# Gated cross-attention plus an FP4 feed-forward on eight cores: GpSimd makes the low parts of all spread weight pieces, with new orders of engines, pieces and cells

## The chip, the cores and the metric

The kernel runs on the 8 cores of one Trainium2 chip. Each core has TensorE (matrix products and transposes), VectorE (DVE), ScalarE (ACT), GpSimd (POOL), and SyncE (SP), which here issues nearly all DMAs. The metric is the device time of one execution in microseconds, set by the slowest core. Every core does the same work on other rows, and there is no exchange between them.

## The reference

The input is x of 4 x 2048 x 512. A layernorm of x queries a context of 77 keys per batch with 8 heads, and the attention's result, times a tanh gate, is added to x. Then a second layernorm goes through a feed-forward of width 1408 whose three products are taken of numbers that are rounded to a 4-bit grid in blocks of 16:

```python
def fp4_quant_dequant(x):
    xb = x.reshape(shape[:-1] + (shape[-1] // BLOCK, BLOCK))
    scale = jnp.max(jnp.abs(xb), axis=-1, keepdims=True) / 6.0
    ...
    q = _GRID[idx] * jnp.sign(xn) * scale
gate = fp4_linear(x, w_gate)
y = fp4_linear(x, w_up)
h = jax.nn.silu(gate) * y
return fp4_linear(h, w_down)
```

## The kernel before

Each core has 1024 rows: 8 tiles of 128 rows, or 4 pairs of tiles. The hidden width is cut into 6 groups g, five of 256 and one of 128. A **cell** (p, g) is one pair of tiles with one hidden group; CELLS lists the 24 cells in the order in which they are computed. A **piece** (g, kind) is one part of a weight matrix (gate, up or down); PIECES lists the 18 pieces in the order in which they are made.

All five engines follow a table of steps written out by hand (SYNC_STEPS, VECTOR_STEPS, GPSIMD_STEPS, SCALAR_STEPS, TENSOR_STEPS). A step is a letter code and a number, an engine does its steps strictly in that order, and semaphores make it wait for what the step needs. The codes that matter here:

- Attention of tile t, in two halves each: LN, LP and Q make the normed query, QT and QC turn it, SC makes logits, SM their maxima (VectorE), EX the exponentials (ScalarE), PT and PC turn these, PV multiplies by the values, and Y (VectorE) adds the result to x. SC of number n waits for Y of number n - 2.
- The feed-forward's input of tile t: Z, XP and XN (second layernorm), XS (block scales, VectorE), XU (times the inverse scale, GpSimd), XR (codes, ScalarE), XQ (rounding, VectorE), XG (times the scale, GpSimd), XT (turn, TensorE), XH (high part, ScalarE), XL (low part, VectorE).
- Weight piece n: WS (scales, VectorE), WU (GpSimd), WR (ScalarE), WQ (VectorE), WG (GpSimd), and then high and low part. The two first pieces are turned on TensorE (WT, WH, WL). All others are spread by DMA instead: WC makes the high part on ScalarE, and WF the low part, value minus high part. WF is the step this change is about: before, WF2 to WF8 stand in GpSimd's table (L625) and WF9 to WF17 in VectorE's (L875).
- Cell number b: GU2b and GU2b+1 are the gate and up products of its two tiles (12 matmuls each, L1002 to L1004); SI (ScalarE) and HM (VectorE) make h; HS, HU, HR, HQ, HG quantize it like x; HT turns it (L923), HH and HL make its two parts; DN (L1026 to L1028) multiplies by the down piece, and DO adds to the output.
- W with a number (L936) in TensorE's table is that many matmuls of the identity whose result is not used. They stand where TensorE would have nothing else to do.

The high and low parts exist because each product is taken as hi*hi + hi*lo + lo*hi. TensorE waits for a piece's low part before GU or DN (wait_for_weights), and SyncE waits for it before it loads the piece three further on into the same buffer. Before, two semaphores count low parts: w_split for GpSimd's, late_split for VectorE's.

Of the kernel before, what the change touches and what calls it, by code (L numbers as in the profile page):

```python
# [204 lines left out]
LN0 B0 WS0 LN1 SM0 SM1 WS1 LN2 Y0 Y1 SM2 WQ0 Z0 LN3 SM3 LN4 Y2 WQ1 WS2 SM4 WL0 Y3 XS0 WL1 SM5 Y4 Z1 WS3  # L205
SM6 Y5 WL2 XQ0 LN5 SM7 WL3 Z2 XS1 Y6 WQ2 Y7 XQ1 SM8 XL0 SM9 WS4 LN6 Y8 Z3 Y9 SM10 XS2 SM11 WQ3 XL1 XQ2 WS5
Y10 Y11 SM12 Z4 LN7 XS3 SM13 Z5 XL2 XS4 HM0 XQ3 Y12 WS6 HM1 HS0 WQ4 XQ4 HM2 XS5 XL3 HQ0 Y13 HM3 SM14 HS1
Z6 WQ5 XQ5 HM4 XL4 WS7 HM5 HQ1 SM15 HL0 XL5 XS6 HS2 HL1 HM6 WS8 HQ2 HM7 HS3 Y14 XQ6 Y15 Z7 WQ6 HL2 HM8 HQ3
HM9 HS4 XS7 DO0 WS9 XQ7 XL6 HQ4 HL3 HM10 DO1 WQ7 HM11 XL7 HS5 WS10 HQ5 DO2 HM12 HM13 HS6 WQ8 HQ6 HM14 HM15
HS7 HL4 DO3 WS11 HL5 HQ7 WQ9 HM16 WS12 HM17 HS8 WQ10 HL6 HM18 HQ8 WF9 HM19 DO4 HL7 HS9 WF10 WS13 HQ9 DO5  # L210
HM20 HM21 WQ11 HS10 WS14 HL8 HM22 HQ10 HM23 WF11 WQ12 HS11 DO6 WS15 HM24 HQ11 WF12 HM25 WQ13 HS12 HL9 WQ14
HM26 WF13 DO7 HM27 HS13 WS16 HQ12 HL10 HL11 WF14 HM28 HQ13 DO8 HM29 HS14 WQ15 HM30 WS17 HQ14 HM31 HL12
HL13 DO9 HM32 HL14 HM33 HS15 WQ16 WF15 DO10 HQ15 HS16 DO11 HM34 HQ16 HM35 WQ17 HL15 HS17 DO12 HQ17 HM36
# [8 lines left out]
HU3 XP7 WG6 HG3 XU7 HU4 WU7 XG7 HG4 WF6 WG7 HU5 WU8 WF7 HU6 HG5 WU9 WG8 HU7 HG6 HG7 WG9 WU10 WF8 HU8 WG10
HG8 WU11 HU9 HG9 WG11 HU10 WU12 HG10 WU13 WG12 HU11 HG11 WG13 WU14 HU12 WG14 WU15 HU13 HG12 HG13 WG15 HU14
HG14 WU16 HU15 HG15 HU16 WU17 WG16 HG16 HU17 HG17 HU18 WG17 HG18 HU19 HG19 HU20 HG20 HU21 HG21 HU22 HU23
HG22 HG23 HU24 HG24 HU25 HG25 HU26 HG26
# [4 lines left out]
WH3 EX6 XN1 PC6 EX7 WR2 QC4 PC7 Q5 XN2 XR1 XH0 EX8 EX9 PC8 PC9 WC2 QC5 WR3 Q6 EX10 XH1 EX11 XR2 XN3 PC10  # L230
PC11 WC3 QC6 SI0 EX12 XN4 XH2 EX13 XR3 PC12 SI1 Q7 PC13 XR4 SI2 WR4 SI3 XN5 QC7 XH3 HR0 WC4 WR5 XR5 XH4
SI4 SI5 HH0 HR1 EX14 XH5 XN6 EX15 HH1 SI6 PC14 SI7 XR6 HR2 PC15 WC5 HH2 WR6 SI8 HR3 SI9 XN7 XH6 XR7 HR4
SI10 HH3 WR7 SI11 WC6 XH7 SI12 SI13 HR5 HH4 WC7 HR6 WR8 SI14 SI15 WR9 HH5 HR7 WC8 HH6 SI16 SI17 WR10 SI18
WC9 HH7 HR8 SI19 WC10 WR11 SI20 SI21 HR9 HH8 WC11 SI22 HR10 SI23 WR12 HH9 WC12 HR11 SI24 SI25 WR13 WR14
# [9 lines left out]
PV12 PT13 GU3 QT7 PV13 XT3 GU4 SC14 XT4 GU5 SC15 HT0 GU6 XT5 GU7 HT1 PT14 GU8 PV14 PT15 GU9 PV15 HT2 GU10
DN0 XT6 DN1 GU11 DN2 HT3 DN3 GU12 XT7 HT4 DN4 GU13 DN5 GU14 DN6 GU15 HT5 GU16 DN7 GU17 HT6 GU18 HT7 GU19
DN8 GU20 DN9 GU21 DN10 HT8 DN11 GU22 DN12 GU23 HT9 GU24 DN13 GU25 HT10 GU26 DN14 GU27 HT11 GU28 DN15 GU29
DN16 GU30 HT12 DN17 GU31 HT13 DN18 GU32 DN19 GU33 HT14 DN20 GU34 DN21 GU35 DN22 HT15 DN23 GU36 DN24 HT16
DN25 GU37 DN26 GU38 DN27 HT17 GU39 DN28 HT18 DN29 GU40 DN30 GU41 DN31 HT19 GU42 DN32 GU43 DN33 HT20 GU44
# [817 lines left out]
```

## Time and profile before

| | |
|---|---|
| median of 3 runs | 267.51 us (267.2 to 268.2) |
| the profiled execution | 267.22 us |
| its span on the slowest core (core 7) | 265.1 us |
| the other cores' spans | 263.0 to 264.8 us |
| busy on core 7: TensorE, VectorE, GpSimd, ScalarE | 258.2, 194.8, 176.4, 131.8 us |
| granted TensorE clock | 1.000 on every core |

The span runs from the first to the last instruction of a core, and the time is 2.1 us longer than it. A matmul's recorded duration overlaps the next one's, so time on TensorE is best read from start to start.

### The profile page before, as it was taken

The numbers are of one execution on the slowest core, as the hardware profiler recorded it, in microseconds if no ns is written. First come the engines' busy times: TensorE is split into PE (matmuls) and PEld (weight loads), VectorE is DVE, ScalarE is ACT, GpSimd is POOL, SyncE is SP. The second block draws the span as 40 slices with busy tenths as digits, with TensorE's granted clock in tenths as the row PEclk, the third lists the DMA queues.
The fourth block names the chain that finished last, engine by engine and source line by source line (L and its number), as shares of the span: only waits on it lengthen the run. The fifth ranks groups of instructions, "written<-read, shape, count | busy, mean of one in ns | idle before, by whom it ended". The sixth has DMA issues, their size and how long they took to land.

```text
span 265.1 us, 4467 instructions; the slowest of 8 cores (263.0 to 265.1 us)
## 1 busy us (share of the span) xinstructions
PE 258.2 (97%) x1432; PEld 218.5 (82%) x1432; DVE 194.8 (73%) x486; ACT 131.8 (50%) x271; POOL 176.4 (67%) x176
## 2 busy tenths in 40 slices
...
GB/s 136 271 159 0 145 150 206 85 209 107 195 65 14 87 208 4 194 123 175 76 137 90 240 103 115 159 97 104 4 132 37 4 0 0 0 7 53 61 83 119
DMA packets 15213, 27.52 MB, mean 104 GB/s; under 512 B 6665, under 2 KB 6921, under 8 KB 15190
## 3 DMA queue, kind: packets, MB, share of 16 engines
...
q14 instruction: 11, 0.09, 0.1%
...
## 4 chain that ended last, share of the span: by engine, by line
PE 69%; POOL 12%; DVE 9%; issue 4%; ACT 2%; DMA 2%; SPq 0%; ACTq 0%
PE gu L1004 10%; PE gu L1002 10%; PE gu L1003 10%; PE tr L923 8%; PE down L1026 5%; PE down L1028 5%; PE down L1027 5%; POOL h L575 5%; PE att L977 5%; PE down L936 5%; POOL w_in L612 3%; POOL w_in L620 3%; PE att L964 2%; DMA xn<-ctx_kv 2%; DVE w_scales L764 1%
## 5 line engine op out<-in xcount | busy, mean ns | idle before, releaser
L1002 PE MATMUL gu<-wgu_hi,xT_hi 128*128 128x512 f32 (+1 forms) x192 | 73.3, 382 | 0.0
L1004 PE MATMUL gu<-wgu_hi,xT_lo 128*128 128x512 f32 (+1 forms) x192 | 71.7, 373 | 0.0
L1003 PE MATMUL gu<-wgu_lo,xT_hi 128*128 128x512 f32 (+1 forms) x192 | 71.3, 371 | 0.0
L575 POOL TENSOR_TENSOR h<-codes,scales 128x512 f32<-128x512 f16 (+2 forms) x27 | 26.9, 996 | 31.1 <-DVE codes L780 31.0
L1004 PEld LDWEIGHTS gu<-wgu_hi,xT_lo 128*128 128x128 f32 x192 | 36.1, 188 | 6.6
L1002 PEld LDWEIGHTS gu<-wgu_hi,xT_hi 128*128 128x128 f32 x192 | 36.3, 189 | 6.0
L1003 PEld LDWEIGHTS gu<-wgu_lo,xT_hi 128*128 128x128 f32 x192 | 36.2, 189 | 6.1
L575 POOL TENSOR_TENSOR h<-h,scales 128x512 f32<-128x512 f32 (+2 forms) x27 | 26.1, 967 | 21.3 <-DVE scales L773 21.2
L620 POOL TENSOR_TENSOR w_in<-codes,w_spread 128x1024 f32<-128x1024 f16 (+1 forms) x16 | 35.2, 2200 | 4.5 <-DVE codes L780 4.5
L780 DVE TENSOR_SCALAR codes<-codes 128x544 uint16<-128x544 uint16 (+3 forms) x53 | 24.6, 471 | 14.9 <-ACT codes L641 14.7
L1026 PE MATMUL down<-wd_hi,hT_hi 128*128 128x512 f32 x82 | 33.3, 406 | 0.6 <-DVE wd_lo L875 0.6
L1028 PE MATMUL down<-wd_hi,hT_lo 128*128 128x512 f32 x82 | 32.2, 392 | 0.0
L1027 PE MATMUL down<-wd_lo,hT_hi 128*128 128x512 f32 x82 | 32.0, 391 | 0.0
L743 ACT ACTIVATE h<-gu 128x256 f32<-128x256 f32 (+1 forms) x48 | 16.7, 362 | 30.2 <-PE gu L1004 15.7
L612 POOL TENSOR_TENSOR w_in<-w_in,w_spread 128x1024 f32<-128x1024 f32 (+1 forms) x16 | 30.4, 1900 | 0.7 <-DMA w_spread<-spread 0.7
L913 DVE SCALAR_TENSOR_TENSOR x<-down,columns,x 128x512 f32<-128x512 f32 x22 | 16.2, 737 | 16.6 <-PE down L1028 16.6
L641 ACT ACTIVATE codes<-w_in 128x1024 f16<-128x1024 bf16 (+1 forms) x18 | 17.7, 984 | 20.4 <-POOL w_in L612 16.7
L885 DVE TENSOR_TENSOR h<-gu,h 128x256 f32<-128x256 f32 (+1 forms) x48 | 18.4, 388 | 11.5 <-ACT h L743 11.4
L641 ACT ACTIVATE codes<-h 128x512 f16<-128x512 bf16 (+2 forms) x27 | 14.9, 551 | 23.7 <-POOL h L575 23.5
L936 PE MATMUL down<-ident 128*128 128x256 bf16 x148 | 24.7, 308 | 1.5 <-POOL ident L560 1.5
L757 ACT ACTIVATE hT_hi<-tr 128x512 fp32r<-128x512 f32 (+2 forms) x27 | 13.5, 513 | 15.2 <-PE tr L923 15.2
L936 PEld LDWEIGHTS down<-ident 128*128 128x128 bf16 x148 | 16.4, 113 | 4.6 <-POOL ident L560 1.5
...
## 6 DMA issues: line engine op xcount, KB each, us to landing
...
```

Source lines behind the costliest of these rows:

```text
L575: pool.tensor_tensor(blocks(buf), blocks(src[:, 0:n]), of_blocks(of[:, 0:n // BLOCK]), ALU.mult).then_inc(done, 1)
L612: pool.tensor_tensor(buf, buf, factors, ALU.mult).then_inc(w_units, 1)
L620: pool.tensor_tensor(by_chunk(buf, n), code[:, 0:piece_size(n)].rearrange("p (o c) -> p c o", c=factors.shape[1]), factors, ALU.mult).then ...
L641: act.activation(gapped_code(code, buf.shape[1]), cut, ACT.Copy, scale=CODE * PAST).then_inc(made, 1)
L780: dve.tensor_scalar(run_of(bits, m, CODE_ROW), gapped_code(bits, m), ROUNDER, ROUNDER, ALU.add, ALU.subtract).then_inc(done, 1)
L936: pe.matmul(down[:, 0, 0:KEEP_COLS], bits[:, 0:P], bits[:, 0:KEEP_COLS], start=True, stop=True)
L1002: pe.matmul(dst, xT_hi[:, t, k, :], hi, start=(k == 0), stop=False)
L1003: pe.matmul(dst, xT_hi[:, t, k, :], lo, start=False, stop=False)
L1004: last = pe.matmul(dst, xT_lo[:, t, k, :], hi, start=False, stop=(k == KD - 1))
L1026: pe.matmul(sum_bank(number), hi, wd_hi[:, slot, k, :], start=first, stop=False)
L1027: pe.matmul(sum_bank(number), hi, wd_lo[:, slot, k, :], start=False, stop=False)
L1028: last = pe.matmul(sum_bank(number), lo, wd_hi[:, slot, k, :], start=False, stop=end)
```

## The change

WF9 to WF17 leave VectorE's table and stand in GpSimd's, so GpSimd makes the low part of every spread piece, one semaphore counts them all, and late_split is gone. The order of the pieces and of the cells is changed, and all five tables are written anew in another order. No other step is added or removed, except that TensorE's unused matmuls (W) are 102 instead of 112.

```diff
-LATE_PIECES = 9
...
-PIECES = [(1, "up"), (1, "gate"), (0, "gate"), (0, "up"), (1, "down"), (0, "down"), (2, "gate"), (2, "up"),
-          (4, "up"), (3, "gate"), (3, "up"), (4, "gate"), (2, "down"), (5, "gate"), (3, "down"), (5, "down"),
+PIECES = [(1, "up"), (1, "gate"), (0, "gate"), (0, "up"), (0, "down"), (1, "down"), (2, "up"), (2, "gate"),
+          (4, "up"), (3, "gate"), (3, "up"), (4, "gate"), (3, "down"), (2, "down"), (5, "gate"), (5, "down"),
           (5, "up"), (4, "down")]
-CELLS = [(0, 1), (0, 0), (1, 1), (1, 0), (2, 0), (2, 1), (3, 1), (3, 0), (0, 2), (1, 2), (2, 2), (0, 3), (3, 2),
-         (0, 4), (2, 3), (1, 3), (3, 3), (2, 4), (1, 4), (0, 5), (2, 5), (1, 5), (3, 4), (3, 5)]
+CELLS = [(0, 1), (0, 0), (1, 0), (1, 1), (2, 1), (2, 0), (3, 0), (0, 2), (3, 1), (1, 2), (2, 2), (0, 3), (3, 2),
+         (0, 4), (1, 3), (3, 3), (2, 3), (2, 4), (0, 5), (2, 5), (1, 5), (1, 4), (3, 4), (3, 5)]
...
 VECTOR_STEPS = """
-LN0 B0 WS0 LN1 SM0 SM1 WS1 LN2 Y0 Y1 SM2 WQ0 Z0 LN3 SM3 LN4 Y2 WQ1 WS2 SM4 WL0 Y3 XS0 WL1 SM5 Y4 Z1 WS3
+LN0 B0 WS0 SM0 LN1 SM1 WS1 LN2 Y0 Y1 SM2 WQ0 Z0 LN3 SM3 LN4 Y2 XS0 SM4 WS2 Y3 WL0 Z1 WQ1 SM5 Y4 LN5 WL1
...
-        w_rounded, w_split, late_split = sem("w_rounded"), sem("w_split"), sem("late_split")
+        w_rounded, w_split = sem("w_rounded"), sem("w_split")
...
-        def split_by(pieces):
-
-            if pieces > LATE_PIECES:
-                return late_split, pieces - LATE_PIECES
-            return w_split, pieces - TURNED
...
-                        sync.wait_ge(*split_by(n - W_BUFS + 1))
+                        sync.wait_ge(w_split, spread_before(n - W_BUFS + 1))
...
-                elif stage == "WF":
-                    dve.wait_ge(w_rounded, spread_before(n + 1))
-                    lo, hi = w_operand(wgu_lo, wd_lo, n), w_operand(wgu_hi, wd_hi, n)
-                    dve.tensor_tensor(lo, by_chunk(w_piece(n)[0], n), hi.bitcast(F32), ALU.subtract
-                                      ).then_inc(late_split, 1)
...
-                    pe.wait_ge(*split_by(pieces))
+                    pe.wait_ge(w_split, spread_before(pieces))
```

The first place is TensorE's queue where the first gate and up product (GU0) begins. Before, from QT5 to the start of GU0 (tr<-ident,q is QT5, att<-v is PV9, the two pairs of att<-wd_hi and att<-kT are SC10 and SC11, down<-ident are the unused matmuls):

```order
L923 MATMUL tr0<-ident,q 128x128 x4
L977 MATMUL att<-v,spT 128x65 x4
L936 MATMUL down<-ident 128x256 x2
L961 MATMUL att<-wd_hi 128x308
L964 MATMUL att<-kT,qT 128x154 x2
L936 MATMUL down<-ident 128x256 x6
L961 MATMUL att<-wd_hi 128x308
L964 MATMUL att<-kT,qT 128x154 x2
L1002 MATMUL gu0<-wgu_hi,xT_hi 128x512
```

The same queue of the changed kernel, from XT1 (tr<-ident,xn) on:

```order
L909 MATMUL tr0<-ident,xn 128x128 x4
L963 MATMUL att<-v,spT 128x65 x4
L922 MATMUL down<-ident 128x256 x2
L947 MATMUL att<-wd_hi 128x308
L950 MATMUL att<-kT,qT 128x154 x2
L988 MATMUL gu0<-wgu_hi,xT_hi 128x512
```

GU0 now follows SC10 at once. The six unused matmuls between SC10 and SC11 are gone, and SC11, PT10 and then GU1 stand behind GU0. GU2 stood behind SC13 and PT12 and now stands ahead of SC12. The four unused matmuls that stood between GU0 and GU1 are gone too.

The second place is VectorE's queue before, at WF14, the low part of piece (3, down). HQ12 is ahead (codes), HL10 and HL11 are hT_lo, WF14 is wd_lo, HM28 is the last row:

```order
L773 RECIPROCAL w_scales<-w_scales 128x32
L780 TENSOR_SCALAR codes<-codes 128x544
L903 TENSOR_TENSOR hT_lo<-tr1,hT_hi 128x512
L903 TENSOR_TENSOR hT_lo<-tr0,hT_hi 128x512
L875 TENSOR_TENSOR wd_lo<-w_in,wd_hi 128x1024
L885 TENSOR_TENSOR h<-gu1,h 128x256
```

In the changed kernel that piece is number 12, and its low part stands in GpSimd's queue, just ahead of that of (2, down). The rows go from HG10 to HU13:

```order
L566 TENSOR_TENSOR h<-codes,scales 128x512
L611 TENSOR_TENSOR w_in<-codes,w_spread 128x1024
L566 TENSOR_TENSOR h<-h,scales 128x512
L603 TENSOR_TENSOR w_in<-w_in,w_spread 128x1024
L566 TENSOR_TENSOR h<-codes,scales 128x512
L566 TENSOR_TENSOR h<-h,scales 128x512
L566 TENSOR_TENSOR h<-codes,scales 128x512
L611 TENSOR_TENSOR w_in<-codes,w_spread 128x1024
L616 TENSOR_TENSOR wd_lo<-w_in,wd_hi 128x1024 x2
L566 TENSOR_TENSOR h<-h,scales 128x512
```

So the low part no longer stands behind VectorE's work on h; it stands behind GpSimd's. The first TensorE step that needs both pieces is DN17, with DN16 ahead of it needing (2, down).

## Rows read from the trace of the kernel before

**Rows 1.** Busy time by stretch: start:end, length, busy us of each engine (instructions).

```profile
140.00:160.00 20.00, 20.00 (x93) 16.55 (x92) 17.33 (x36) 9.04 (x16) 17.90 (x11) 1.00 0.50 144
160.00:180.00 20.00, 20.00 (x93) 16.71 (x92) 13.63 (x33) 7.47 (x13) 15.64 (x11) 1.00 0.45 123
```

**Rows 2.** TensorE's waits: line, what ended it, us, times, longest.

```profile
PE down L1026 <- DVE wd_lo L875: 0.6, 1, 0.6
```

**Rows 3.** TensorE's timeline at the first products: start, duration, engine, line.

```profile
51.55 0.82 PE L936 MATMUL down<-ident 128*128 128x256 bf16 x6
52.14 0.38 PE L961 MATMUL att<-wd_hi 128*128 128x308 f32 x1
...
52.77 0.50 PE L1002 MATMUL gu<-wgu_hi,xT_hi 128*128 128x512 f32 x1
...
56.62 0.27 PE L936 MATMUL down<-ident 128*128 128x256 bf16 x1
56.98 1.11 PE L977 MATMUL att<-v,spT 77*128 77x65 f32 x8
```

**Rows 4.** Timeline around 182 us, VectorE and TensorE.

```profile
181.61 1.22 DVE L875 TENSOR_TENSOR wd_lo<-w_in,wd_hi 128x1024 fp32r<-128x1024 f32 x1
181.89 0.63 PE L923 MATMUL tr<-ident,h 128*128 128x128 f32 x4
183.09 0.47 PE L1026 MATMUL down<-wd_hi,hT_hi 128*128 128x512 f32 x1 [0.57 <-DVE wd_lo L875]
...
187.29 0.63 PE L923 MATMUL tr<-ident,h 128*128 128x128 f32 x4
187.68 0.47 PE L1026 MATMUL down<-wd_hi,hT_hi 128*128 128x512 f32 x1
```

**Rows 5.** VectorE's timeline at the start: the statistics of tile 1 (LN1), then SM1.

```profile
10.29 0.63 DVE L787 BATCH_NORM_STATS2 columns<-x 128x6 f32<-128x512 f32 x1
10.96 0.18 DVE L789 BATCH_NORM_AGGREGATE columns<-columns 128x2 f32<-128x6 f32 x1
...
13.69 0.48 DVE L820 TENSOR_REDUCE columns<-att 128x4 f32<-128x308 f32 x1 [0.30 <-PE att L964]
```

**Rows 6.** Timeline at WF9, VectorE between two GpSimd steps.

```profile
141.10 2.44 POOL L620 TENSOR_TENSOR w_in<-codes,w_spread 128x1024 f32<-128x1024 f16 x1
142.20 2.43 DVE L875 TENSOR_TENSOR wgu_lo<-w_in,wgu_hi 128x1024 fp32r<-128x1024 f32 x1
143.51 2.02 POOL L575 TENSOR_TENSOR h<-codes,scales 128x512 f32<-128x512 f16 x1
```

**Rows 7.** Groups by line and shape: busy us, mean ns, idle before.

```profile
L620 POOL TENSOR_TENSOR w_in<-codes,w_spread 128x1024 f32<-128x1024 f16 x13 | 31.4, 2416 | 2.5 <-DVE codes L780 2.5
L612 POOL TENSOR_TENSOR w_in<-w_in,w_spread 128x1024 f32<-128x1024 f32 x13 | 26.9, 2070 | 0.0
...
L625 POOL TENSOR_TENSOR wgu_lo<-w_in,wgu_hi 128x1024 fp32r<-128x1024 f32 x5 | 11.9, 2387 | 2.1 <-ACT wgu_hi L730 2.1
...
L575 POOL TENSOR_TENSOR xn<-xn,scales 128x512 f32<-128x512 f32 x8 | 8.5, 1060 | 2.6 <-DVE scales L773 2.6
L575 POOL TENSOR_TENSOR xn<-codes,scales 128x512 f32<-128x512 f16 x8 | 8.3, 1040 | 0.0
```

**Rows 8.** GpSimd's timeline: WF3, WF6, WF7 and HG11.

```profile
58.50 2.37 POOL L625 TENSOR_TENSOR wgu_lo<-w_in,wgu_hi 128x1024 fp32r<-128x1024 f32 x1 [0.24 <-ACT wgu_hi L730]
...
109.83 2.39 POOL L625 TENSOR_TENSOR wgu_lo<-w_in,wgu_hi 128x1024 fp32r<-128x1024 f32 x1 [1.10 <-ACT wgu_hi L730]
...
118.37 2.40 POOL L625 TENSOR_TENSOR wgu_lo<-w_in,wgu_hi 128x1024 fp32r<-128x1024 f32 x1 [0.77 <-ACT wgu_hi L730]
...
166.56 1.96 POOL L575 TENSOR_TENSOR h<-codes,scales 128x512 f32<-128x512 f16 x1 [1.82 <-DVE codes L780]
```

**Rows 9.** TensorE's timeline: first matmul of GU14, and HT11.

```profile
117.06 0.39 PE L1002 MATMUL gu<-wgu_hi,xT_hi 128*128 128x512 f32 x1
...
170.50 0.63 PE L923 MATMUL tr<-ident,h 128*128 128x128 f32 x4
```

More of the change, by code:

```diff
@@ L202 @@
+WA13 WB12 WE12 WD13 WA14 WB13 WE13 WB14 WA15 WE14 WD14 WB15 WA16 WE15 WD15 WB16 WE16 WD16 WA17 WB17 WD17
+WE17 OS0 OS1 OS2 OS3 OS4 OS5 OS6 OS7
 """
 VECTOR_STEPS = """
[L205 to L208 removed]
@@ L209 @@
[L209 to L213, printed above, removed]
@@ L214 @@
-WF16 HM37 HS18 DO13 HQ18 HL16 HM38 DO14 HM39 HS19 WF17 HQ19 HL17 HM40 HS20 DO15 HM41 HM42 HL18 HQ20 HL19
-HS21 DO16 HQ21 HS22 HM43 HS23 HL20 HQ22 HQ23 DO17 HM44 HS24 DO18 HM45 HS25 HQ24 HL21 DO19 HM46 HM47 HL22
-HS26 HQ25 HL23 DO20 HL24 HQ26 DO21 HL25 HL26 DO22 DO23
+LN0 B0 WS0 SM0 LN1 SM1 WS1 LN2 Y0 Y1 SM2 WQ0 Z0 LN3 SM3 LN4 Y2 XS0 SM4 WS2 Y3 WL0 Z1 WQ1 SM5 Y4 LN5 WL1
+SM6 WS3 Y5 XQ0 WL2 XS1 SM7 WQ2 WL3 Z2 Y6 XQ1 Y7 SM8 XL0 SM9 WS4 Z3 Y8 LN6 WQ3 SM10 Y9 XL1 XS2 SM11 Z4 XS3
+XQ2 LN7 WS5 Y10 HM0 Y11 HM1 XQ3 SM12 Z5 HS0 XL2 WQ4 XS4 HM2 SM13 XL3 WS6 Y12 HQ0 HM3 XQ4 HS1 XS5 HM4 Y13
@@ L217 @@
+WQ16 DO10 HM33 HS16 HQ16 DO11 HM34 HM35 HS17 HL15 HQ17 DO12 HL16 HM36 DO13 HL17 WQ17 HM37 HS18 HM38 DO14
+HM39 HQ18 HS19 HM40 HL18 HQ19 HM41 HS20 DO15 HQ20 DO16 HM42 HS21 HS22 HQ21 HM43 HS23 HL19 DO17 HL20 HM44
+HQ22 HL21 HM45 HQ23 HS24 HL22 DO18 HQ24 HS25 DO19 HM46 HQ25 HM47 HS26 HL23 DO20 HL24 HQ26 DO21 HL25 HL26
+DO22 DO23
 """
 GPSIMD_STEPS = """
-LP0 WU0 LP1 WU1 LP2 WG0 XP0 LP3 LP4 WG1 XU0 XP1 WU2 LP5 XG0 XP2 XU1 WG2 XG1 WU3 LP6 WF2 XP3 XU2 WG3 XG2
-WF3 XP4 LP7 XU3 WU4 XU4 XG3 XP5 WU5 HU0 XG4 WG4 XU5 HG0 HU1 XP6 XG5 WF4 HG1 WU6 XU6 HU2 WG5 HG2 WF5 XG6
@@ L222 @@
[L222 to L225, printed above, removed]
+LP0 LP1 WU0 LP2 WU1 XP0 WG0 LP3 XU0 LP4 XP1 WG1 LP5 WU2 XG0 XU1 WG2 XP2 XG1 WU3 WF2 XP3 LP6 WG3 XU2 WF3
+XG2 XP4 XU3 WU4 LP7 XG3 XP5 HU0 WG4 XU4 WU5 HG0 XG4 HU1 WF4 HG1 XU5 WG5 XP6 XG5 WU6 WF5 XU6 HU2 WG6 HG2
@@ L226 @@
+XP7 HU3 XG6 WU7 XU7 HG3 HU4 XG7 WG7 WF6 HG4 WF7 HU5 WU8 HG5 WU9 HU6 WG8 HG6 WG9 HU7 WU10 HG7 WF8 WG10 WF9
+HU8 WF10 HG8 WU11 HU9 HG9 WG11 WU12 HU10 WF11 HG10 WG12 HU11 WU13 HG11 HU12 HG12 WG13 WF12 WF13 HU13 WU14
+HG13 WU15 WG14 HU14 HG14 WU16 WF14 WG15 HU15 HG15 WF15 WG16 HU16 WF16 HG16 HU17 WU17 HG17 HU18 WG17 HG18
+HU19 WF17 HG19 HU20 HG20 HU21 HG21 HU22 HU23 HG22 HG23 HU24 HU25 HG24 HG25 HU26 HG26
 """
 SCALAR_STEPS = """
-Q0 QC0 EX0 EX1 PC0 Q1 PC1 QC1 WR0 EX2 Q2 PC2 WR1 EX3 QC2 PC3 WH0 XN0 EX4 WH1 PC4 Q3 EX5 QC3 PC5 WH2 Q4 XR0
@@ L230 @@
[L230 to L234, printed above, removed]
```

43 lines of the change are left out of this document (26 added, 17 removed).

## The prediction

> **What bounds the kernel now.** I read the busy times first: TensorE is busy 258.2 of 265.1 us (the table above), and from 140 to 180 us it has no idle time at all while the other engines do [rows 1]. So the second view was its waits. The list names one inside the feed-forward, 0.6 us at a down product that waited for VectorE's wd_lo, at line 875 [rows 2]. A busy TensorE can still do useless work, so the third view was its timeline. Up to GU0 it goes at the pace of the attention chain, and unused matmuls fill the holes. From GU0 at 52.77 us on it goes from one real step to the next. The time is therefore: when GU0 begins, plus the real work from there, plus fillers and holes. The real work is the same steps before and after, so only three things can move the end: fillers taken out behind SC10, the hole at 182 us, and new holes where a low part or an h unit now comes late.
>
> **Fillers.** Before, SC10 is followed by six unused matmuls, from 51.55 to 52.14 [rows 3], because SC11 must wait for a Y on VectorE; then SC11 takes 0.63 and GU0 starts at 52.77. After, GU0 stands at 51.55 and SC11 behind it. That saves 0.59. Between GU0 and GU1 one more unused matmul costs 0.36, from 56.62 to 56.98 [rows 3], and two further places of the same pattern 0.11 and 0.13. Sum 0.59 + 0.36 + 0.11 + 0.13 = 1.19 us. The other 102 unused matmuls stay, so the pace up to SC10 is meant to be what it was. What covers this gain: GU0 needs the low part of tile 0, which VectorE had made well before; GU1 needs XL1, which moves ahead of XS2 and SM11 in VectorE's queue. If TensorE has to wait there, it loses what it saved, up to 1.19.
>
> **The hole at 182 us.** HT12 starts at 181.89 and the next step, DN17, at 183.09: 1.20 us. The same pair at HT13 takes 187.68 - 187.29 = 0.39 [rows 4]. So 0.81 us is lost, because WF14 on VectorE starts only at 181.61 and takes 1.22, behind HQ12 and two hT_lo [rows 4]. After, the low part of that piece is GpSimd's WF12. The hole goes away if GpSimd is in time (below): 0.81 us.
>
> **The start.** LN1 now stands behind SM0. On core 7, the slowest, VectorE was idle before SM1 for 0.30, and LN1 costs 0.63 + 0.18 = 0.81 [rows 5]. It then pushes SM1 by 0.51. On a core whose context arrives earlier, SM0 would come up to 0.81 sooner instead. Bounds: -0.81 to +0.51. The slowest core is the one whose context was late, so I take +0.3.
>
> **What nine more steps cost GpSimd.** One low part of 128x1024 takes 2.39 us there [rows 7] and 1.22 on VectorE [rows 4]. Six of the nine have that size; the three of the narrow group have half the elements, estimated at half, 1.2. That is 6 x 2.39 + 3 x 1.2 = 17.9 us. Against it stands what the old place cost GpSimd. WF9 on VectorE started at 142.20 while GpSimd's WG10 ran to 143.54, took 2.43 instead of 1.2, and then GpSimd's next step, which takes 1.04 elsewhere, took 2.02 [rows 6, 7]. The two do not run together. There are four such GpSimd steps (the last at 166.56, 1.96 long [rows 8]), 0.92 to 1.05 each, 3.9 in all, which come back.
>
> The Trainium skill (SBUF — State Buffer, section "SBUF: two separate sides") says that VectorE's operations with two SBUF inputs and GpSimd's hold one shared port pair in turn, whoever starts first. By that rule, the trace agrees, with 2.43 and 2.02 us. Its page Perfetto Trace Analysis (section "Optimizing Scalar/DVE Operations") adds that offloading between these two engines might not help; here that speaks against the change, since the work gets twice as long and stays on the same port. It would give the last rival below.
>
> Does GpSimd become late? Two stretches decide, and both are bounded by rows.
>
> First, WF3 to WF7. Before, WF3 starts at 58.50 and WF7 at 118.37 [rows 8], 59.87 us apart. After, the queue between them holds one HU (1.06) and one WU (2.07) less and one XG (1.04) more [rows 7], so 57.78 if GpSimd also keeps all its waits. WF3 starts 1.04 earlier, at 57.46, because XG2 now follows it. So WF7 starts at 115.2 and ends at 117.6 at the latest. The waits of before include 1.10 and 0.77 for ScalarE's wgu_hi [rows 8] and a further 1.5 or so; with none it ends at 114.2. TensorE now needs WF7 for GU14 (before GU16). Before, GU14 came 64.29 us behind GU0 [rows 3, 9]. Without the 0.60 of fillers and with SC11 (0.63) in between, it comes at 51.55 + 64.32 = 115.9. The stall is between nothing and 1.7. XP4 no longer waits for Z4, and WC6 stands earlier in ScalarE's queue, so I lean to the low end and take 0.3.
>
> Second, WF7 to HG11. Before: 118.37 to 168.52, 50.15 us [rows 8]. After, the stretch holds one HU (1.06), net 1.5 WU (3.0) and three WF (7.17) more, 11.2 in all, and loses the 3.9 of the port: 57.5. WF7 starts between 111.8 (no waits) and 115.2; from the middle, 113.5, the stretch ends at 171.0 if all waits of before stay. TensorE reaches HT11 170.50 - 117.06 = 53.44 behind GU14 [rows 9], at 169.3. But about 6.9 of those 50.15 were plain waits: GpSimd was ahead and idle, for VectorE's codes above all (1.82 in one place [rows 8]), and busy only 17.90 and 15.64 of 20 us [rows 1]. An engine with more to do waits less, so I take no stall. The upper bound, from a WF7 at 115.2, is an end at 172.7: TensorE then loses 3.4 in all up to HT11, the 1.7 at GU14 included.
>
> Behind that TensorE's need is looser, and VectorE, 13.63 of 20 us busy [rows 1], loses 9 steps and cannot be the one that is late. SyncE loads the piece three further on only when this low part is made, and what stands behind that wait in its queue are scales and rows of later pieces. GpSimd itself comes to that piece four or more of its own steps later, of 1.0 to 2.4 us each [rows 7], which covers the load; without that cover GpSimd would wait, and that is part of rival 3.
>
> **Sum.** 267.22 (the profiled execution) - 1.19 - 0.81 + 0.3 + 0.3 = 265.8 us. The median of the runs, 267.51, is 0.3 above the profiled one; I stay at 265.8, 0.6% under the median. A measurement here tells about 0.5% from no change, which is 1.3 us: below 266.2 counts as faster.
>
> **The rivals.**
> 1. *The fillers were only the sign of waits.* TensorE waits as long at GU1, XT2 or GU2 as it was filled before. XT2 is tight: it follows GU0, SC11, PT10, GU1, PT11, PV10, QT6, PV11 and GU1's end, near 61.0, while GpSimd ends XG2 at 57.46 + 2.37 + 1.04 = 60.9. If GpSimd is 1.2 late there, the gain is the hole alone: 267.22 - 0.81 + 0.3 = 266.7. Chance 0.17.
> 2. *GpSimd is late at GU14.* The 1.7 of the upper bound: 267.22 - 2.0 + 0.3 + 1.7 = 267.2. For it: GpSimd was busy nearly without a break there. Against it: GU14's need lies near the middle of the bounds. Chance 0.12.
> 3. *GpSimd becomes the bound at 130 to 175 us* (the other side). It keeps all its waits, since the chain of an h unit has fixed latencies through three engines, and adds 11.2 us. TensorE then waits at GU14 and at HT8 to HT11, 3.4 in all: 267.22 - 2.0 + 0.3 + 3.4 = 268.9. If the 3.9 of the port stay too, because other steps of VectorE meet the new ones, it is 272.8. The sum without holes is 265.5, and 1.3 above the median is 268.8, so it decides from 3.3 us of holes on. Against it: the 6.9 of waits that can shrink. Chance 0.09.
> 4. *The change doesn't do what it says:* the low parts on GpSimd hold the port against VectorE's steps, so VectorE gains nothing. VectorE's steps on h read PSUM or one SBUF input, and the trace shows none drawn out beside GpSimd's WF3 to WF8. Chance 0.02, time as rival 1.
>
> **How the numbers follow.** The forecast, 264.8 to 266.2, has 0.60. Rivals 1 and 2 and 4, 266.3 to 267.5, have 0.31; 0.02 of them still lie under 266.2. Rival 3 has 0.09 and lies above 268. To leave no more than 2 in 10 out, the range reaches from 264.7 (all gains, the start at -0.5) to 267.4. The forecast's own range is 264.8 to 266.2. Faster 0.62, same 0.29, slower 0.09.
>
> **What the profile after should show.** GU0 begins about 0.9 before its old time (1.2 less the start's 0.3), with no unused matmul behind it. GU14 begins within 0.5 us of 63.7 + 0.63 = 64.3 behind GU0. No wait of TensorE for wd_lo at DN16 or DN17. GpSimd is busy 18 - 4 = 14 us more, near 190, VectorE less by nine steps of 1.2 to 2.4, some 13, near 182. No GpSimd h step takes 2 us. I am wrong if TensorE's waits name GpSimd with more than a microsecond, if GU0 starts where it did, or if the granted clock falls in the places where fillers were taken out; it is 1.00 in every stretch now [rows 1], so no row prices that.

## The result and the profile after

The changed kernel takes 266.41 us (median of 18 runs) where before takes 267.76 (median of 18 runs on the same chips). The ratio is 0.9963, with a 95% interval of 0.9946 to 0.9979: about 1.0 us faster, an interval without 1 in it, but under the 0.5% that the prediction had set as its bound. The medians in this document are over all runs; ratios, and the differences worked out from them, leave out runs in a second, slower state with a lower granted clock (one of 285.17 us here). It lies inside the predicted range (264.7 to 267.4), 0.6 above the 265.8 named and 0.2 above the forecast's own range.

The head of the page of the changed kernel, from its slowest core (core 3); the profiled execution took 266.71 us:

```profile
span 264.9 us, 4447 instructions; the slowest of 8 cores (260.7 to 264.9 us)
PE 256.9 (97%) x1422; PEld 217.6 (82%) x1422; DVE 182.7 (69%) x477; ACT 130.6 (49%) x271; POOL 189.8 (72%) x185
```

VectorE lost 12.1 us of work (it had 194.8) and GpSimd gained 13.4 (it had 176.4), while TensorE, which sets the time, is busy only 1.3 us less (ten unused matmuls are gone). The two stretches of [rows 1] in the changed kernel (the same columns):

```profile
140.00:160.00 20.00, 20.00 (x94) 16.73 (x94) 12.18 (x29) 8.90 (x16) 18.07 (x12) 1.00 0.53 162
160.00:180.00 20.00, 20.00 (x95) 16.74 (x95) 13.37 (x35) 7.01 (x12) 17.75 (x12) 1.00 0.19 50
```

TensorE is still without a gap there, at a granted clock of 1.00. GpSimd is busy 2.1 us more in the second stretch. TensorE's waits, where [rows 2] stood:

```profile
PE gu L988 <- DVE h L871: 0.6, 1, 0.6
PE down L1012 <- DVE x L899: 0.5, 1, 0.5
```

The wait for wd_lo is gone, and a new one names VectorE's h (line 871) ahead of a gate product. The first products, where [rows 3] stood:

```profile
52.14 0.39 PE L947 MATMUL att<-wd_hi 128*128 128x308 f32 x1
52.36 0.69 PE L950 MATMUL att<-kT,qT 128*128 128x154 f32 x4
52.79 0.49 PE L988 MATMUL gu<-wgu_hi,xT_hi 128*128 128x512 f32 x1
```

GU0 follows SC10 (52.14) within 0.65 us, where before it took 1.97. But SC10 itself is later, so GU0 begins at 52.79, as before at 52.77. HT12, DN16 and DN17, where [rows 4] stood (first matmul of each):

```profile
177.64 0.64 PE L909 MATMUL tr<-ident,h 128*128 128x128 f32 x4
...
180.87 0.39 PE L1012 MATMUL down<-wd_hi,hT_hi 128*128 128x512 f32 x1
...
184.95 0.39 PE L1012 MATMUL down<-wd_hi,hT_hi 128*128 128x512 f32 x1
```

No row there carries a wait: the hole is gone on all eight cores. WF13, the low part that DN16 needs, ends at 179.67 on GpSimd, 1.20 ahead of it. VectorE's start, where [rows 5] stood:

```profile
12.87 0.48 DVE L811 TENSOR_REDUCE columns<-att 128x4 f32<-128x308 f32 x1 [2.16 <-PE att L950]
13.27 0.68 DVE L778 BATCH_NORM_STATS2 columns<-x 128x6 f32<-128x512 f32 x1
...
14.09 0.45 DVE L811 TENSOR_REDUCE columns<-att 128x4 f32<-128x308 f32 x1
```

SM0 starts at 12.87 on core 3 (12.92 before, on core 7), and with LN1 behind it SM1 starts at 14.09 instead of 13.69.

**The ledger.** Read from TensorE's start to start, in us, the late core of before (7) beside that of the changed kernel (3); QT0 is the first transpose:

| stretch | before | after | difference | predicted |
|---|---|---|---|---|
| start of QT0 | 10.46 | 10.48 | +0.02 | 0 |
| QT0 to PV0 | 6.24 | 6.81 | +0.57 | +0.3 |
| PV0 to SC10 | 34.10 | 34.85 | +0.75 | 0 |
| SC10 to GU14 | 66.26 | 64.67 | -1.59 | -1.19 + 0.3 |
| GU14 to GU26 | 46.52 | 46.60 | +0.08 | 0 |
| GU26 to GU47 | 86.76 | 86.75 | -0.01 | -0.81 |
| GU47 to DN47 | 10.64 | 10.64 | 0 | 0 |

The rows add to -0.18, as DN47 moves from 260.98 to 260.80. One pair of executions carries the scatter of its start, so the columns are worth more than their sum. Between the markers of each row but the first both kernels do the same steps, so the differences are waits and fillers. PV0 to SC10 is 34.09 to 34.10 on all cores before, and 34.69 to 34.85 on seven of eight after (35.32 on the other). GU26 to GU47 is 86.69 to 86.86 on all cores before. After, it is 85.94 to 85.97 on five cores and 86.31, 86.42 and 86.75 on cores 7, 5 and 3. These three are the cores that end last. So the 0.81 was gained on every core, and lost again in part or whole on those that count.

The rest of the difference between the two profiled executions, 0.3, lies outside the span, and it is no scatter. The time less the span of the longest core is 1.75 to 1.86 us in all 18 runs of the changed kernel, and 2.10 to 2.22 in 42 runs of before. It goes with the place of the low parts, not with the orders: 2.13 to 2.25 where experiments 1 and 4 have them on VectorE, 1.74 to 1.87 where experiments 2, 3 and 5 to 8 have them on GpSimd. So some 0.36 of the 1.0 us came of the move alone, outside all that the ledger shows. No trace shows what this time is, and the prediction had no term for it.

Where it was lost stands in GpSimd's timeline of core 3:

```profile
172.54 2.40 POOL L611 TENSOR_TENSOR w_in<-codes,w_spread 128x1024 f32<-128x1024 f16 x1 [0.79 <-DVE codes L771]
174.89 4.78 POOL L616 TENSOR_TENSOR wd_lo<-w_in,wd_hi 128x1024 fp32r<-128x1024 f32 x2
...
182.51 1.05 POOL L566 TENSOR_TENSOR h<-codes,scales 128x512 f32<-128x512 f16 x1 [0.75 <-DVE codes L771]
187.38 1.29 POOL L603 TENSOR_TENSOR w_in<-w_in,w_spread 128x512 f32<-128x512 f32 x1 [3.82 <-DMA w_in<-w_by_chunks]
188.63 1.30 POOL L611 TENSOR_TENSOR w_in<-codes,w_spread 128x512 f32<-128x512 f16 x1
189.89 1.06 POOL L566 TENSOR_TENSOR h<-h,scales 128x512 f32<-128x512 f32 x1
```

WF12 and WF13 are the pair at 174.89; WF12 ends at 177.30. Then WU15 waits 3.82 us for the load of piece 15, and HU14 (189.89) stands behind it and WG14. HU14 leads over ScalarE and VectorE to the h that GU33 waits for (192.98, 0.81 late). Why the load is late, in the chain of work that ended last (start, duration, what):

```profile
178.07 0.62 SPq L537
178.69 0.04 issue
178.74 8.57 DMA w_in<-w_by_chunks
```

and in SyncE's queue before, at the load of the same piece number:

```profile
167.63 0.33 SPq L499 DMA_DIRECT2D w_in<-w_by_chunks  x1
```

The load (WD15) reuses piece 12's buffer, so it waits for WF12. Before, VectorE had made that low part by 167.6. Now GpSimd makes it by 177.30, and the load goes out at 178.74, behind the spread of the factors (WE15, line 537), and takes 8.57 us to land. Before, SyncE's table had WD15 ahead of WE15; the changed one has them the other way round. WE15 waits for piece 15's factors to be stored, and those for VectorE's scales (WS15, which ends at 175.37), so the load also waits for VectorE's work.

### The profile page after: what moved, and what is told of

It is laid out like the page before. It is cut to its first block, busy times and chain, and to the rows that moved or that the text cites. A ratio compares the mean times of both kernels' runs of the same rounds, so it can differ in the third digit from the quotient of the medians.

```text
span 264.9 us, 4447 instructions; the slowest of 8 cores (260.7 to 264.9 us)
## 1 busy us (share of the span) xinstructions
PE 256.9 (97%) x1422; PEld 217.6 (82%) x1422; DVE 182.7 (69%) x477; ACT 130.6 (49%) x271; POOL 189.8 (72%) x185
## 4 chain that ended last, share of the span: by engine, by line
PE 84%; DMA 6%; DVE 3%; ACT 3%; POOL 1%; issue 1%; SPq 1%; ACTq 0%
PE gu L988 14%; PE gu L990 14%; PE gu L989 13%; PE tr L909 9%; PE down L1012 6%; PE down L1014 6%; PE down L1013 6%; PE att L963 6%; PE down L922 4%; DMA w_in<-w_by_chunks 3%; PE att L950 3%; DMA xn<-ctx_kv 2%; PE att L947 1%; DMA spread<-w_scales 1%; ACT sp L686 1%
## 5 line engine op out<-in xcount | busy, mean ns | idle before, releaser
L566 POOL TENSOR_TENSOR h<-codes,scales 128x512 f32<-128x512 f16 (+2 forms) x27 | 24.0, 887 | 22.8 <-DVE codes L771 22.7
L566 POOL TENSOR_TENSOR h<-h,scales 128x512 f32<-128x512 f32 (+2 forms) x27 | 24.3, 902 | 16.3 <-DVE scales L764 16.2
L922 PE MATMUL down<-ident 128*128 128x256 bf16 x138 | 23.5, 311 | 1.5 <-POOL ident L551 1.5
L616 POOL TENSOR_TENSOR wgu_lo<-w_in,wgu_hi 128x1024 fp32r<-128x1024 f32 (+1 forms) x10 | 21.7, 2174 | 0.0
```

Source lines behind the costliest of these rows:

```text
L566: pool.tensor_tensor(blocks(buf), blocks(src[:, 0:n]), of_blocks(of[:, 0:n // BLOCK]), ALU.mult).then_inc(done, 1)
L922: pe.matmul(down[:, 0, 0:KEEP_COLS], bits[:, 0:P], bits[:, 0:KEEP_COLS], start=True, stop=True)
```

## The experiments

**1. The low parts back on VectorE.** The changed kernel's orders with WF9 to WF17 in VectorE's queue, each at the place where ScalarE has the high part ready.

```diff
 VECTOR_STEPS
+... WQ10 WF9 DO4 ... WS12 WF10 HQ8 ... HM22 WF11 HQ10 ... WQ13 WF12 HM27 ... HS13 WF13 HM28 ... HS14 WF14 HQ14 ...
 GPSIMD_STEPS
-... WG10 WF9 HU8 WF10 HG8 ... HU10 WF11 HG10 ... WG13 WF12 WF13 HU13 ... WU16 WF14 WG15 ...
+... WG10 HU8 HG8 ... HU10 HG10 ... WG13 HU13 ... WU16 WG15 ...
```

> The changed kernel's orders, pieces and cells, with WF9 to WF17 on VectorE again, each placed in its queue where ScalarE's high part is ready. Theory (the low parts' place is worth little on the path; the new orders carry the gain and the loss): within 0.5 us of the changed kernel, with VectorE some 12 us busier, GpSimd 13 less, and GpSimd steps on h of 2 us where a low part on VectorE meets them. Rival (GpSimd's freedom from the shared port is what removed the hole at 182 us): holes of TensorE at lines 1026 or 1002 that name wd_lo or wgu_lo, and 0.8 to 2 us slower than the changed kernel.

It took 270.49 us, a ratio to before of 1.0108 (1.0083 to 1.0133), so some 3.9 us more than the changed kernel. "Within 0.5 us" fell. Up to GU26 nothing moved (GU2 to GU26 takes 100.91 as in the changed kernel). The loss is 0.74 us ahead of DN16 and 0.94 to 2.98 us ahead of GU33, on every core. The waits name VectorE's output sum (x) ahead of DN16 and its h ahead of GU33, not a low part as the rival had it. On core 1 another 1.68 us went right behind GU33, with the granted clock at half for 3.4 us. What a low part costs on VectorE beside GpSimd, on core 0 (WG13, then WF13):

```profile
170.06 2.39 POOL L619 TENSOR_TENSOR w_in<-codes,w_spread 128x1024 f32<-128x1024 f16 x1 [0.78 <-DVE codes L779]
...
170.39 3.15 DVE L874 TENSOR_TENSOR wd_lo<-w_in,wd_hi 128x1024 fp32r<-128x1024 f32 x1 [0.40 <-ACT wd_hi L729]
```

1.22 us of work took 3.15, ending 1.09 after GpSimd's step. So in this order the low parts on VectorE cost it the time of GpSimd's steps as well, and the h steps behind come late. The move to GpSimd is worth up to 3.9 us in the new order, some 0.4 of it outside the span. I placed the nine steps by ScalarE's times alone, and another placing may be better.

**2. The low parts on GpSimd in the old order.** Before's tables, WF9 to WF17 in GpSimd's queue at ScalarE's times.

```diff
 GPSIMD_STEPS
+... WU10 WF8 WF9 HU8 HG8 WF10 WU11 ... HU10 WF11 WU12 ... HU11 WF12 HG11 ... WG14 WF13 WU15 WF14 HU13 ...
```

> The kernel before with only WF9 to WF17 moved to GpSimd, each placed where ScalarE's high part is ready; every other order as before. Theory: the hole of 0.8 us at HT12 to DN17 shrinks or goes, but small new ones of 0.5 to 1.5 us come up where GpSimd is just in time before (HT8, GU22), so within 0.5% of before, 266.5 to 268.5. Rival (GpSimd becomes the bound between 130 and 175 us): TensorE waits for GpSimd's h with 3 us or more, 269.5 to 272.

272.97 us, a ratio of 1.0228 (1.0186 to 1.0270). The hole at 182 us is gone, with no wait between HT12 and DN17. In its place stand waits for GpSimd's and VectorE's work: 0.62 and 2.57 ahead and behind GU22, 0.25 and 0.5 at GU27 and GU29, 1.74 ahead of HT12, on six of eight cores, 5.7 in all. On the other two the granted clock was at half for 3.4 us behind the wait at GU22, which cost them 1.6 more there and spared them 1.6 of the waits behind. So the move alone loses what rival 3 feared, and more; it is the order made for it that keeps GpSimd in time.

**3. LN1 ahead of SM0 again.**

```diff
 VECTOR_STEPS
-LN0 B0 WS0 SM0 LN1 SM1 WS1
+LN0 B0 WS0 LN1 SM0 SM1 WS1
```

> The changed kernel with LN1 ahead of SM0 in VectorE's queue, as it was before. Theory (the start costs the late core 0.6 us because SM1 and the exponentials behind it come later): on a core whose first transposed query comes late, the time from QT0 to PV0 falls from 6.7 to 6.1 or 6.2 us; a core whose context came early starts PV0 up to 0.9 later than in the changed kernel. In the median over runs 0 to 0.6 us faster than the changed kernel. Rival (LP1 ahead of the first weight step on GpSimd is what costs it): QT0 to PV0 stays at 6.7.

267.02 us, ratio 0.9972 (0.9949 to 0.9995), not told apart from the changed kernel. The trace tells more. On the cores whose QT0 begins last, QT0 to PV0 takes 6.37 us, against 6.68 to 6.81 in the changed kernel and 6.05 to 6.24 before. So LN1's place is 0.3 us of the 0.6. PV0 to SC10 did not change: 34.69 to 34.86 on six cores and 35.20 on one; on core 6, at half the clock for 6.9 us there, it was 39.88. The other 0.3 comes from elsewhere in the start.

**4. Only the fillers and GU0, in before.** The kernel before with TensorE's queue changed between SC10 and GU2 and nothing else.

```diff
 TENSOR_STEPS
-SC10 W6 SC11 GU0 PT10 W1 PT11 W1 PV10 QT6 PV11 XT2 W2 SC12 GU1 SC13 PT12 GU2
+SC10 GU0 SC11 PT10 PT11 PV10 QT6 PV11 XT2 SC12 GU1 SC13 PT12 GU2
```

> The kernel before with only TensorE's queue changed: GU0 stands directly behind SC10 and the ten unused matmuls between SC10 and SC12 are gone. Theory (fillers cost their own time as predicted): SC10 is as early as before and GU14 comes 1.2 us earlier behind it, with the end 1.2 us earlier or a little less, near 266.4. Rival (they only covered waits): TensorE waits at SC11, SC12 or GU1 for what it saved, and the end moves by less than 0.4.

271.6 us, ratio 1.0181 (1.0151 to 1.0211). SC10 to GU0 fell to 0.65 as wanted, but SC10 to GU2 rose from 13.6 to 14.8 us, on core 7:

```profile
55.53 1.07 PE L922 MATMUL tr<-ident,sp 128*77 128x128 f32 x8 [1.87 <-DVE xT_lo L850]
```

PT10 needs a transpose bank that VectorE frees by XL1, and XL1 stands late in the old order. On four of the eight cores it then cost another 3.2 us (SC10 to GU2 17.9). The stretches on one of these, core 6, and then on core 7 (start:end, length, busy us of TensorE, its weight loads, VectorE, ScalarE, GpSimd, granted clock, DMA share, GB/s):

```profile
50.00:57.00 7.00, 5.13 (x32) 4.40 (x32) 5.02 (x14) 5.04 (x14) 5.36 (x7) 1.00 0.77 183
57.00:64.00 7.00, 6.68 (x35) 6.45 (x36) 4.45 (x11) 5.54 (x9) 5.00 (x3) 0.58 0.32 93
```

```profile
50.00:57.00 7.00, 4.81 (x28) 3.86 (x26) 4.98 (x12) 5.04 (x15) 5.39 (x6) 1.00 0.77 247
57.00:64.00 7.00, 7.00 (x49) 6.49 (x50) 6.35 (x20) 6.75 (x12) 5.37 (x9) 1.00 0.34 88
```

Both had the same wait, and only the first shows a granted clock of 0.58 behind it, which is 1.2 GHz for most of the 7 us. So the wait made the fall possible and did not decide it. The seven runs of this kernel bear this out: in each, two to five cores have a mean clock of 0.979 to 0.987, where before has none under 0.991 in 38 of its 42 runs. Removing fillers alone loses 1.8%, 4.8 us. The changed kernel has XL1 ahead of XS2 and SM11 on VectorE and GU1 between PT10 and PT11, and no wait there; that these two are what it takes was not tried by itself.

**5. The load of piece 15 ahead of the spread.**

```diff
 SYNC_STEPS
-WB15 WA16 WE15 WD15 WB16
+WB15 WA16 WD15 WE15 WB16
```

> The changed kernel with one change of SyncE's order alone: the load of piece 15 (WD15) stands ahead of the spread of piece 15's factors (WE15) instead of behind it. Theory: the wait that replaced the one at 182 us, at GU33 (0.81 us on core 3, 0.46 on core 5, 0.37 on core 7, none on the others), comes of that load: it can be issued once GpSimd's WF12 has ended (177.30 on core 3), but is issued at 178.74, behind WE15. It should then be issued at about 177.4, piece 15 be in place some 1.3 us earlier, and GU33 wait on no core; GU26 to GU47 takes 85.95 to 86.0 us on every core, where core 3 took 86.75, and the time is 0 to 0.8 us below the changed kernel's. Rival: the 8.6 us that the load takes to land is the queue's and grows when WE15 is pushed behind it, or WE15 comes late for WU15; then a wait of 0.3 us or more stays before GU33 on the late cores and the time is that of the changed kernel.

266.47 us, ratio 0.9942 (0.9917 to 0.9966). GU26 to GU47 takes 85.94 to 85.97 on all eight cores; core 3 took 86.75 in the changed kernel. GU33 waits nowhere. SyncE's queue on core 3 (line 490 is the load, 537 the spread), and GpSimd's WU15:

```profile
177.57 0.42 SPq L490 DMA_DIRECT2D w_in<-w_by_chunks  x1
178.30 0.62 SPq L537 DMA_DIRECT2D w_spread<-spread  x1
```

```profile
185.52 1.29 POOL L603 TENSOR_TENSOR w_in<-w_in,w_spread 128x512 f32<-128x512 f32 x1 [1.72 <-DMA w_spread<-spread]
```

The load goes out 1.17 us earlier, right after WF12 (which ends at 177.53 here), and lands after 3.5 us where it took 8.6 (DMA view of that stretch, transfer, size, us to landing, first the changed kernel, then this one):

```profile
w_in<-w_by_chunks SPq DMA_DIRECT2D x1, 256.0 KB, 8.6
```

```profile
w_in<-w_by_chunks SPq DMA_DIRECT2D x1, 256.0 KB, 3.5
```

WU15 is then only 1.86 us earlier, because now the spread comes last. This is half of the rival, without its effect: GpSimd had 0.7 us left over at HU14. The theory holds. The wait comes of the load's place, and removing it, with SyncE's order of before at this place, is worth what each core had lost there, up to 0.8 us. In whole runs the two kernels cannot be told apart (their intervals overlap).

**6. Attention pair 7 moved ahead.**

```diff
 VECTOR_STEPS
-... XS1 SM7 WQ2
+... SM7 XS1 WQ2
 SCALAR_STEPS
-PC6 WR2 WH3 EX7 QC4 XR1 PC7
+PC6 EX7 WR2 WH3 PC7 QC4 XR1
```

> The changed kernel with attention pair 7 moved ahead: SM7 ahead of XS1 on VectorE, EX7 ahead of WR2 and WH3 and PC7 ahead of QC4 and XR1 on ScalarE. Theory: up to SC10 the changed kernel is slower than before because its order there makes VectorE idle for 0.56 us ahead of Y7 (45.09 us on core 3), which no longer happens here: PV0 to SC10 falls from 34.85 us (34.7 to 34.9 over the cores) towards the 34.1 of before, by 0.3 to 0.6 us, and the time by as much. Rival: VectorE's idle time there is cover for something else (TensorE's or GpSimd's chain, XU1 and WU3), and PV0 to SC10 stays within 0.15 us of 34.8.

270.37 us, ratio 1.0103 (1.0059 to 1.0147): a miss. Core 1, TensorE's PT7 and XT0:

```profile
43.06 0.63 PE L908 MATMUL tr<-ident,sp 128*77 128x128 f32 x4 [1.10 <-DVE wgu_lo L861]
45.01 0.72 PE L908 MATMUL tr<-ident,xn 128*128 128x128 f32 x4 [1.32 <-ACT qT L677]
```

QT4, PT7 and XT0 take turns in two transpose banks, and XT0 needs the one that QC4 empties. With PC7 ahead, QC4 waits for PT7's transpose, and XT0 for QC4. On every core TensorE waits 1.04 to 1.10 us ahead of PT7 and 1.32 ahead of XT0. PV0 to SC10 became 37.2 to 39.7, the longer ones with the granted clock at half for 3.4 or 6.8 us. The run says nothing on the question it was made for, which stays open.

**7. Fillers and SC11 put back in the changed kernel.**

```diff
 TENSOR_STEPS
-SC10 GU0 SC11 PT10 GU1 PT11 PV10 QT6 PV11 XT2 GU2
+SC10 W6 SC11 GU0 PT10 W1 GU1 PT11 W1 PV10 QT6 PV11 XT2 W2 GU2
```

> The changed kernel with before's order of TensorE around SC10 and ten fillers put back: SC10 W6 SC11 GU0 PT10 W1 GU1 PT11 W1 ... XT2 W2 GU2. Theory (the fillers and SC11 ahead of GU0 were worth what they take, and nothing takes their place): SC10 to GU0 goes from 0.65 back to 1.9 to 2.0 us; SC11 then no longer stands behind GU0, so GU2 is later by the ten fillers and what SC11 waits for SC10, 0.6 to 1.2 us, on every core, the rest of the kernel is unchanged, and the time is 0.6 to 1.2 us above the changed kernel's. Rival (a wait behind them absorbs it): GU2, or at the latest GU14, is back within 0.3 us of the changed kernel's and the time is the same.

268.9 us, ratio 1.0050 (1.0024 to 1.0075). SC10 to GU2 went from 10.36 to between 12.68 and 12.73 us on every core, everything up to GU26 behind it stayed within 0.02, and the runs show the same: 0.87% is 2.3 us. That is twice the 0.6 to 1.2 expected, though the sign was right. On core 4, SC10, the six fillers and SC11:

```profile
50.17 0.39 PE L947 MATMUL att<-wd_hi 128*128 128x308 f32 x1
...
50.92 0.82 PE L922 MATMUL down<-ident 128*128 128x256 bf16 x6
52.76 0.38 PE L947 MATMUL att<-wd_hi 128*128 128x308 f32 x1 [1.02 <-DVE x L823]
```

SC11 starts 2.59 us after SC10, where before it took 1.34 (50.80 to 52.14, [rows 3]), because it waits for a Y on VectorE, and that Y is later in the new order. In the changed kernel GU0 stands between them, and SC11 carries no wait. The 2.3 us are those of fillers and GU0's place together; they were not taken apart. Rival 1 of the prediction, fillers as the sign of waits, is half true: the wait is real, and it costs nothing where GU0 stands ahead of it.

**8. Two low parts made twice.** The changed kernel with the operation of WF9 and WF12 done again in the same place, 2.4 us each.

```diff
+                    if n in (9, 12):
+                        pool.tensor_tensor(lo, by_chunk(w_piece(n)[0], n), hi.bitcast(F32), ALU.subtract
+                                           ).then_inc(again, 1)
+                        pool.wait_ge(again, 1 + (n == 12))
                     pool.tensor_tensor(lo, by_chunk(w_piece(n)[0], n), hi.bitcast(F32), ALU.subtract
                                        ).then_inc(w_split, 1)
```

> The changed kernel with the low parts of pieces 9 and 12 made twice on GpSimd (the same operation again, 2.4 us each). Theory (GpSimd's order has slack up to 182 us, but the load that waits for WF12 has none): piece 9's second time is hidden, GU22 and GU26 stay where they are within 0.5 us (slack of 2.98 us at GU22 and 2.73 at GU26), while after WF12 the load of piece 15 goes out 2.4 us later and DN16's piece, with 1.2 us of slack, comes late: a wait of about 1.2 us before DN16 and 1 to 2 us more before GU33 on all cores, in sum 2 to 3.2 us. Rival (GpSimd is the bound from 130 us on, rival 3 of the prediction): each 2.4 us shows in full, GU22 or GU26 late by over 1.5 us, and the time 4 us or more above the changed kernel's.

269.67 us, ratio 1.0069 (1.0043 to 1.0095), some 2.8 us above the changed kernel. TensorE's waits on core 1:

```profile
PE down L1016 <- POOL wd_lo L620: 1.5, 1, 1.5
...
PE tr L913 <- POOL h L566: 0.8, 1, 0.8
```

Of WF9's 2.4 us, 1.27 came through (GU2 to GU26 102.13 to 102.19 on every core, 100.91 in the changed kernel), at HT8, a step I had not named. WF12's came through as 1.73 ahead of DN16, and GU33 then had no wait of its own, since TensorE came later to it. The sum, 3.0, is in the range expected, but its parts are not where they were put: the first was said to be hidden within 0.5. GpSimd has about 1.1 us to spare at 142 us and 0.7 at 177. It is no bound in the changed kernel, but near one.

## Why the prediction was right or wrong

**The direction was right, the size not.** 1.0 us came of the 1.7 forecast against the median, and 0.36 of that lies outside the spans, where the sum had no term. In the spans the start and the stretch up to SC10 cost 1.2 to 1.4 us where 0.3 was put; SC10 to GU14 gave 1.59 where 0.89 was put; and the load at GU33 took back up to 0.81. That 266.41 is only 0.6 from 265.8 is in part luck: errors of about a microsecond each way met in the sum. By one of its own signs the prediction was wrong: GU0 was not to start where it did, and it started at 52.79 for 52.77.

**The hole at 182 us** (-0.81) went as worked out, on all cores: HT12 to DN17 carries no wait. Experiment 2 shows the same from the move alone: there WF14 ends at 185.90 on core 7, ahead of HT12 (187.98).

**The fillers.** SC10 to GU0 was to fall by 1.22 and fell by 1.32. SC10 to GU14 fell by 1.59. The sum had -1.19 + 0.3 for it, so this term was undersized. The account of why it works was too simple: fillers were not work that can be dropped. Experiment 4 dropped them in the old order and lost 4.8 us. Experiment 7 shows that GU0 ahead of SC11 covers a wait of over a microsecond. In the new order the ten fillers and the place of GU0 together are worth 2.3 us; the 1.19 was read from the old one.

**GpSimd at GU14.** The bounds were 114.2 and 117.6 for the end of WF7, with TensorE there at 115.9. The changed kernel's rows of WF7 and of what follows it:

```profile
113.63 2.40 POOL L616 TENSOR_TENSOR wgu_lo<-w_in,wgu_hi 128x1024 fp32r<-128x1024 f32 x1
115.99 1.07 POOL L566 TENSOR_TENSOR h<-h,scales 128x512 f32<-128x512 f32 x1
```

It ends at 116.03 and GU14 starts at 116.81: no stall, and 0.78 to spare. This margin is not owed to the later SC10. On all 32 cores of the changed kernel and experiments 3, 5 and 6, WF7 ends 63.88 to 63.91 behind SC10 and 0.76 to 0.79 ahead of GU14, while PV0 to SC10 lies anywhere between 34.68 and 39.88. Where GU14 came about 2.4 us later behind SC10 (experiment 7), WF7 came as much later, and the margin was 0.77 to 0.78 again. So up to here GpSimd goes at the pace of the chain that also brings TensorE there. The two bounds took its queue for a clock of its own, with or without the waits of before, and the +0.3 priced a stall that none of these runs has.

**GpSimd at HT11.** From WF7's start to HG11's end GpSimd took 54.84 us (50.14 before), where the prediction had 57.5 with all waits kept. Its idle time in the stretch fell from 7.0 to 4.5 us. So "an engine with more to do waits less" held: HG11 ended at 168.47, 1.86 ahead of HT11.

**The step that failed: "the pace up to SC10 is meant to be what it was".** It cost 0.59 to 0.75 us on seven cores and 1.23 on core 6, and nothing in the sum stood for it. The old order holds this stretch at 34.08 to 34.11 us on all 24 cores of before and experiments 2 and 4; the new one has it from 34.69 to 35.47 on the 16 cores of experiments 7 and 8, without a fall of the granted clock there, so it lost its steadiness too. The stretch from TensorE's SC6 to SC8, and the sum over the whole from PV0 to SC10, on core 7 before (columns as in [rows 1]):

```profile
34.21:43.35 9.14, 8.94 (x79) 8.28 (x77) 8.87 (x24) 8.84 (x20) 6.69 (x11) 1.00 0.62 194
...
sum 34.10, PE 33.61 PEld 29.70 DVE 31.57 ACT 28.72 POOL 23.91; mean PE 11.20 PEld 9.90 DVE 10.52 ACT 9.57 POOL 7.97
```

and on core 3 after:

```profile
34.02:44.86 10.84, 10.70 (x88) 9.39 (x86) 10.22 (x26) 10.03 (x25) 8.83 (x10) 1.00 0.61 189
...
sum 34.85, PE 33.64 PEld 29.66 DVE 31.58 ACT 27.65 POOL 26.25; mean PE 11.21 PEld 9.88 DVE 10.53 ACT 9.22 POOL 8.75
```

VectorE does the same work, 31.6 us, in both. It is idle 2.5 us of the stretch before and 3.3 after, and those 0.74 are the 0.75 by which the stretch is longer. Most of it is one new wait, ahead of Y7, for the PV that TensorE makes:

```profile
45.09 0.18 DVE L817 RECIPROCAL columns<-att 128x4 f32<-128x4 f32 x1 [0.56 <-PE att L963]
```

TensorE's busy time doesn't tell, as fillers fill it. SC6 to SC8 is 1.7 us longer and the rest 0.95 shorter, but PT5 and WT2 now stand in the middle part, so only the sum compares like with like. Which of the moved steps makes VectorE wait is not settled: the one try at it (experiment 6) was spoilt. I had compared what stands ahead of SC10 on TensorE and counted fillers there, and not worked through VectorE's order. VectorE has the least idle time there of the engines that do no fillers; that its order sets the stretch's pace is argued from this and not shown by a run.

**The start** was mis-sized: +0.57 to +0.63 on late cores instead of +0.3. Experiment 3 gives 0.3 to LN1's place, which is the value taken; another 0.3 comes of other steps, and no run says which.

**SyncE's load.** That four or more steps of GpSimd cover the load was the second step that failed. Between WF12 and WU15 stand just four steps, and GpSimd gets through them 6.3 us after WF12's end (177.30 to 183.56). The load needs 1.4 to be issued and 8.6 to land, 10.0. The queue had also been read too lightly: WE15 had been put ahead of this load, and it waits for VectorE's scales of piece 15. The prediction had named the missing cover as a part of rival 3, with GpSimd as the bound. It happened alone and at another place, GU33, up to 0.81 us on the cores that end last. Experiment 5 shows it.

**GpSimd's load and the port.** GpSimd is busy 189.8 us (forecast near 190) and VectorE 182.7 (near 182). No h step on GpSimd takes 2 us any more: the group of line 566 on h has 1047 ns in the mean.

```profile
L566 POOL TENSOR_TENSOR h<-codes,scales 128x512 f32<-128x512 f16 x18 | 18.8, 1047 | 9.0 <-DVE codes L771 8.9
```

So the 3.9 us of waits for the port were won back, as forecast. Experiment 1 brought such waits back, most of them on VectorE's side (3.15 us for 1.22 of work). By the Trainium skill (SBUF — State Buffer, section "SBUF: two separate sides"), GpSimd and a VectorE operation with two SBUF inputs hold a shared port pair in turn. The trace agrees, with steps of 2.39 and 3.15 us that end one after the other. The Trainium skill's page Perfetto Trace Analysis (section "Optimizing Scalar/DVE Operations") says that offloading between the two might not help. Here it did help in the new order (experiment 1, 3.9 us), and in the old order it did not (experiment 2, 6 us lost).

**The rivals.** Rival 3, GpSimd as the bound from 130 us on, is what experiment 2 shows in the old order, and experiment 8 puts the new one about a microsecond away from it. Rivals 1 and 2 give the measured time by number (266.3 to 267.5), but neither mechanism occurred: GU1, XT2 and GU2 carry no wait in the changed kernel, and GU14 has 0.78 us to spare.
